# Graph network: a step made of a pair of edge tiles and a node tile

**Profiler page.** The page is one execution under the profiler, slowest core; times in us unless marked ns, Lnnn a source line. Parts: engine busy times, 40 slices in busy tenths (PEclk is TensorE's granted clock), DMA queues, the critical chain, the costliest instruction groups (busy, mean ns, idle before and its releaser), DMA issues. The chain is left out here.

```text
span 1606.9 us, 35011 instructions
## 1 busy us (share of the span) xinstructions
PE 1206.5 (75%) x7647; PEld 930.2 (58%) x7647; DVE 1130.1 (70%) x2899; ACT 551.6 (34%) x1464; POOL 1132.1 (70%) x1142
## 2 busy tenths in 40 slices
PE   3591299898867776709998888874698888888883
PEld 3490177777755554608866666652566666666662
DVE  8898478777766574426665555558488888888887
ACT  2780033333322213003433333321444444444443
POOL 6478777777777755777777777773377777777771
PEclk9795599999999998659999999997699999999997
DMA  7634278887866652419887777772477777776773
GB/s 205 191 99 120 66 231 237 236 234 231 241 180 188 196 132 67 114 36 285 263 243 223 223 223 225 222 202 55 147 217 205 207 209 204 208 208 203 205 204 77
DMA packets 251993, 299.80 MB, mean 187 GB/s; under 512 B 81796, under 2 KB 223476, under 8 KB 251263
## 3 DMA queue, kind: packets, MB, share of 16 engines
q1 hardware_dynamic: 192217, 180.48, 36.2%
q0 software_dynamic: 46800, 113.69, 27.6%
q10 hardware_dynamic: 12906, 4.81, 1.3%
HBM read 224.60 MB, written 74.59 MB: 186 GB/s over the span
## 5 line engine op out<-in xcount | busy, mean ns | idle before, releaser
L236 POOL DMA_INDIRECT ring<-atable_dram,step_src x336 | 359.4, 1070 | 121.8 <-issue 101.2
L236 POOL DMA_INDIRECT ring<-btable_dram,step_src x336 | 319.0, 949 | 105.8 <-issue 87.7
L1455 DVE TENSOR_TENSOR nodes<-bank,nodes 128x260 f32 (+1 forms) x672 | 286.1, 426 | 145.4 <-PE bank L1430 106.7
L1640 POOL DMA_INDIRECT ring<-node_dram,step_src x320 | 310.1, 969 | 97.6 <-issue 83.6
L1367 ACT ACTIVATE work<-bank 128x384 f32<-128x384 f32 x313 | 153.4, 490 | 505.9 <-PE bank L1412 505.9
L1430 PE MATMUL bank<-x_nodes,work 128*128 128x260 f32 x672 | 190.7, 407 | 70.8 <-DVE x_nodes L1471 70.7
L1430 PE MATMUL bank<-ring,work 128*128 (+1 forms) x672 | 206.8, 405 | 48.8 <-issue 29.2
L1690 PE MATMUL bank<-w_comb,ring 128*128 128x256 f32 x672 | 213.6, 400 | 0.2 <-ACT ring L1650 0.2
L1698 PE MATMUL bank<-ring 128*128 128x256 f32 x672 | 200.9, 381 | 0.4 <-ACT ring L1655 0.4
L1411 PE MATMUL bank<-w_edge_comb,work 128*128 128x256 f32 x626 | 187.7, 380 | 0.0
L1650 ACT ACTIVATE ring<-bank 128x128 f32<-128x128 f32 x336 | 93.0, 277 | 242.6 <-PE bank L1685 240.5
(11 more groups left out here) (233 smaller groups left out, 1748.7 us busy)
## 6 DMA issues: line engine op xcount, KB each, us to landing
ring<-parts_dram SPq DMA_DIRECT2D x336, 192.0 KB
parts_dram<-work SPq DMA_DIRECT2D x156, 384.0 KB, 2.9
x_nodes<-in_edge_attr_dram SPq DMA_DIRECT2D x40, 256.0 KB
hot<-in_edge_attr_dram SPq DMA_DIRECT2D x38, 256.0 KB
ring<-atable_dram,step_src POOLq DMA_INDIRECT x336
ring<-btable_dram,step_src POOLq DMA_INDIRECT x336
ring<-node_dram,step_src POOLq DMA_INDIRECT x336
x_nodes<-in_edge_attr_dram SPq DMA_DIRECT2D x40, 128.0 KB
```

Source lines behind the costliest of these rows:

```text
L236: pool.indirect_dma_start(self.ring[:, v % RING, :], None, table_dram, bass.IndirectOffsetOnAxis(ap=k.step_src[:, v:v + 1], axis=0)).then_ ...
L1455: dve.tensor_tensor(to, ps[b], to, ALU.add).then_inc(added, 1)
L1640: pool.indirect_dma_start(node[:, v % RING, :], None, table_dram, bass.IndirectOffsetOnAxis(ap=k.step_src[:, v:v + 1], axis=0)).then_inc(n ...
```

**Timings so far.**

| what | value |
|---|---|
| median of 3 runs (lowest to highest) | 1612.59 us (1609.55 to 1614.81) |
| the profiled execution, time / span | 1608.92 us / 1606.9 us |
| TensorE busy | 1206.5 us, 75% |
| VectorE busy | 1130.1 us, 70% |
| GpSimd busy | 1132.1 us, 70% |
| ScalarE busy | 551.6 us, 34% |
| scatter matmuls of the attention layers in the trace | 195.7 to 600.9 us, 724.7 to 1107.4 us |
| combine matmuls of the edge network | 1155.9 to 1583.0 us |

**Task.**

```python
h = (x @ W).reshape(-1, heads, ch)                       # gat_conv, twice
e = leaky_relu(al_s[src] + al_d[dst], 0.2)
ex = exp(e - segment_max(e, dst)[dst])
alpha = ex / segment_sum(ex, dst)[dst]
out = segment_sum(alpha[:, :, None] * h[src], dst)       # one row of h gathered per edge
...
node_proj = node_h @ W_node + b_node                     # edge network
m1 = node_proj[src] * (dist @ W_dist + b_dist)           # one row gathered per edge
m2 = edge_h @ W_edge + b_edge
m = tanh(concatenate([m1, m2], axis=1) @ W_comb)
h = segment_sum(m, dst)
h = h / norm(h, axis=1, keepdims=True)
```

**Change tried.** A step is now a pair of edge tiles (256 edges) and a node tile. There are 157 pairs and 176 steps; each step has two matmuls that accumulate in PSUM and one addition. A pair is gathered and worked once per layer, in the order of the pairs, and stays in its ring until all of its steps are done; steps read its slot's number from a list into a register of TensorE. In the edge network all operations before the scatter are made for a pair at a time, the messages stay in a ring of 24 pairs, and the last 19 steps only scatter. In the first attention layer the weighting is done in place in the ring. The lists of slots are computed with the others while the edges are prepared (not shown).

```diff
@@ -45,10 +45,14 @@
 FULL_KEY_ROWS = (ET - 1) // KEYS
 PAD_NODE = NPAD - 1
 
-TURN = 16
-STEPS = (ET + NT + TURN - 1) // TURN * TURN
+PAIRS = (ET + 1) // 2
+TILES = 2 * PAIRS
+STEPS = PAIRS + NT - 1
+TURN = 8
 TURNS = STEPS // TURN
-VC = 3
+
+ROLLED = 19
+VC = 2
...
+    def gather(self, k, pool, table_dram, t):
+
+        if t >= BEHIND:
+            self.report(pool, t - BEHIND)
+        pool.indirect_dma_start(self.ring[:, t % (2 * RING), :], None, table_dram,
+                                bass.IndirectOffsetOnAxis(ap=k.tile_src[:, t:t + 1], axis=0)
+                                ).then_inc(self.landing[t % LANDING], 16)
...
+            if t == 2 * RING - SPARE:
                 pool.wait_ge(k.ex_used, 1)
-            if v >= RING:
-                if H > 1:
-                    pool.wait_ge(msg_ready, (v - RING) // 2 + 1)
-                else:
-                    pool.wait_ge(summed, v + 1 - RING)
-            rows.gather(k, pool, table_dram, v)
-        for v in range(STEPS - BEHIND, STEPS):
-            rows.report(pool, v)
+            if t >= 2 * RING and t % 2 == 0:
+
+                pool.wait_ge(summed, t // 2 - RING + NT)
+            rows.gather(k, pool, table_dram, t)
+        for t in range(TILES - BEHIND, TILES):
...
-        def body(it, batch, with_tiles):
+        slot_regs = [pe.alloc_register(f"{name}slot{s}") for s in range(LIST)]
+
+        def body(it, batch):
+            slots = step_list(pe, slot_regs, k.slot, it, RING)
             for s in range(TURN):
                 v, b = TURN * it + s, s % SUMS
...
+                if still(v, tiles):
+                    turn(v, s, it)
...
+                    need = pe.value_load(k.need[0:1, bass.ds(it, 1), s:s + 1].rearrange("a i s -> a (i s)"), min_val=2,
+                                         max_val=TILES)
+                    pe.wait_ge(rows.landed, need)
...
+                pair = rows.pair(slots[s])
+                for n in range(2):
+                    last = pe.matmul(ps[b], onehot[:, s % MSGS, n, :], pair[:, n * cols:(n + 1) * cols],
+                                     start=n == 0, stop=n == 1)
+                last.then_inc(summed, 1)
+                if still(v, tiles):
+                    products(v, s)
...
-                    dve.tensor_scalar(onehot[:, b, :], k.iota_n[0:TE, :], k.step_dst[:, step],
-                                      step_ex[:, step, :].rearrange("p a c -> p (a c)"), ALU.is_equal,
-                                      ALU.mult).then_inc(msg_ready, 1)
+                dst = step_dst[:, step, :].rearrange("p a n -> p (a n)")
+                at_least(dve, summed, v + 1 - MSGS)
+                if H > 1:
+                    dve.tensor_tensor(onehot[:, m, :, :], bcast(k.iota_n[0:TE, :], [[0, 2], [1, P]]),
+                                      bcast(dst, [[1, 2], [0, P]]), ALU.is_equal).then_inc(onehot_ready, 1)
+                    if still(v, PAIRS):
+
+                        pair = rows.pair(TURN * batch + s).rearrange("p (x c) -> p x c", c=D // H + 1)
+                        weights = step_ex.rearrange("p (v n) h -> p v (n h)", n=2)[:, step, :].rearrange("p a x -> p (a x)")
+                        dve.wait_ge(rows.landed, 2 * v + 2)
+                        dve.tensor_tensor(pair, pair, bcast(weights, [[1, 2 * H], [0, D // H + 1]]),
+                                          ALU.mult).then_inc(msg_ready, 1)
+                else:
+                    weights = step_ex.rearrange("p (v n) -> p v n", n=2)[:, step, :].rearrange("p a n -> p (a n)")
+                    for n in range(2):
+                        last = dve.tensor_scalar(onehot[:, m, n, :], k.iota_n[0:TE, :], dst[:, n:n + 1],
+                                                 weights[:, n:n + 1], ALU.is_equal, ALU.mult)
...
+            for t in range(TILES):
+                q, n = t // 2, t % 2
+                if n == 0 and q >= HELD:
+                    pool.wait_ge(gated_ready, q + 1 - HELD)
+                pool.indirect_dma_start(node[:, q % HELD, n, :], None, table_dram,
+                                        bass.IndirectOffsetOnAxis(ap=k.tile_src[:, t:t + 1], axis=0)
+                                        ).then_inc(node_in[q % HELD], 16)
...
+            def turn(v, s):
+                pe.wait_ge(gated_ready, v + 1)
 
                 at_least(pe, turned_out, v - 1)
-                pe.transpose(ps_t[s % 2][:, 0:TE], gated[:, s % 4, :], k.ident[0:TE, 0:TE]).then_inc(turned, 1)
+                for n in range(2):
+                    last = pe.transpose(ps_t[s % 2][:, n, :], gated[:, s % 2, n, :], k.ident[0:TE, 0:TE])
+                last.then_inc(turned, 1)
 
...
+                for n in range(2):
+                    last = pe.matmul(ps_z[s % 2][:, n * D:(n + 1) * D], gated_t[:, s % 2, n, :], k.w_comb1[:, :],
+                                     start=True, stop=True)
+                last.then_inc(combined, 1)
...
             def body(it):
-                for s in range(RING):
-                    v = RING * it + s
-                    if not isinstance(v, int) or v + 1 <= LAST:
-                        turn(v + 1, s + 1, it)
-                    combine(v, s)
-                    if not isinstance(v, int) or v >= 2:
-                        scatter(v - 2, (s - 2) % RING, it if s >= 2 else it - 1)
-
-            rolled(pe, STEPS // RING, body, 2)
-            scatter(LAST - 1, RING - 2, STEPS // RING - 1)
-            scatter(LAST, RING - 1, STEPS // RING - 1)
+                slots = step_list(pe, regs, k.msg_slot, it, MSG_RING)
+                for s in range(TURN):
+                    v = TURN * it + s
+                    if still(v + 1, PAIRS):
+                        turn(v + 1, s + 1)
+                    if still(v, PAIRS):
+                        combine(v, s)
+                    if not isinstance(v, int) or v >= PLACE_LAG:
+                        scatter(v - PLACE_LAG, (s - PLACE_LAG) % TURN, slots[s])
...
             def gate(v, s, it):
...
+                r = s % HELD
+                dve.wait_ge(node_in[r], 32 * it + 32)
+                dve.wait_ge(parts_in[r], 16 * it + 16)
+                at_least(dve, turned, v - 1)
+                dve.tensor_tensor(gated[:, s % 2, :, :], node[:, r, :, :], parts[0:TE, r, :, D:D + HID],
                                   ALU.mult).then_inc(gated_ready, 1)
 
             def add_part(v, s):
                 dve.wait_ge(combined, v + 1)
                 at_least(dve, msg_ready, v - 1)
-                dve.tensor_tensor(z[:, s % 2, :], ps_z[s % 2][:, :], parts[0:TE, s % RING, 0:D],
+                dve.tensor_tensor(z[:, s % 2, :].rearrange("p (n c) -> p n c", n=2),
+                                  ps_z[s % 2].rearrange("p (n c) -> p n c", n=2), parts[0:TE, s % HELD, :, 0:D],
                                   ALU.add).then_inc(z_ready, 1)
 
...
+            def body(it):
+                before = step_list(dve, regs, k.node_tile_before, it, NT)
+                for s in range(TURN):
+                    v = TURN * it + s
+                    if still(v + 1, PAIRS):
+                        gate(v + 1, s + 1, it + (s + 1) // TURN)
+                    if still(v, PAIRS):
+                        add_part(v, s)
+                    place(v, s)
+                    if not isinstance(v, int) or v >= SUM_LAG:
+                        add(v - SUM_LAG, (s - SUM_LAG) % TURN, bass.ds(before[s], 1))
...
-            def body(it):
-                for s in range(RING):
-                    if s % LIST == 0:
-                        before = step_list(dve, regs, k.node_tile_before, RING // LIST * it + s // LIST, NT)
-                    v = RING * it + s
-                    if s % 2 == 0 and (not isinstance(v, int) or v + 2 <= LAST):
-                        gate(v + 2, s + 2, it + (s + 2) // RING)
-                    add_part(v, s)
-                    if s % 2 == 0:
-                        place(v, s)
-                    if not isinstance(v, int) or v >= SUM_LAG:
-                        add(v - SUM_LAG, (s - SUM_LAG) % RING, bass.ds(before[s % LIST], 1))
```

More of the change, by code:

```diff
@@ L61 @@
 ROW = D + 4
-SUM_LAG = 3
+SUM_LAG = 2
+MSG_RING = 24
+PLACE_LAG = 1
+BY_RING, BY_MSG = (205, 13), (171, 12)
+assert all(p * BY_RING[0] >> BY_RING[1] == p // RING and p * BY_MSG[0] >> BY_MSG[1] == p // MSG_RING
+           for p in range(STEPS))
 LIST = 8
@@ L208, in keep_for_all @@
     k.ones3 = k.sb("ones3", [DC + 1, P], BF16)
-    k.ring = k.sb("ring", [P, RING * ROW])
+    k.ring = k.sb("ring", [P, 2 * RING * ROW])
     k.work = k.sb("work", [P, 3900])
-    k.step_ex = k.sb("step_ex", [TE, STEPS * 4])
+    k.step_ex = k.sb("step_ex", [TE, ETP * 4])
     k.bank = [k.ps(f"bank{i}", [P, 512]) for i in range(8)]
@@ L220, in __init__, with report @@
     def __init__(self, k, name, width):
-        self.ring = k.ring[:, 0:RING * width].rearrange("p (s c) -> p s c", c=width)
+        self.width = width
+        self.ring = k.ring[:, 0:2 * RING * width].rearrange("p (s c) -> p s c", c=width)
```

(189 more changed lines are left out.)

223 lines of the change are left out of this document (102 added, 121 removed).

**Estimate beforehand.** It took GpSimd's gathers to pace the attention layers and a serial ring across VectorE and TensorE to pace the changed edge network. 1612.6 + 101 (edge network) - 50 (layers) gave about 1660 us, between 1615 and 1700.

**Effect.** The kernel now needs 2.4% more time.

The kernel after takes 1650.72 us (median of 4 runs, 1649.17 to 1654.9) against 1612.41 us for the kernel before in the same comparison: 1.0242 times as long, 95% interval 1.0216 to 1.0269. The profiled execution, the slowest of the four, has a span of 1653.2 us, 46.3 us more than before.

The account below looks back on a forecast made before the run.

Parts of the forecast that it names:

- gathers saved in the attention layers: Attention layers: 314 gathered tiles instead of 336 take away 31 and 28 us, of which about 50 us were counted.
- a serial ring: Edge network: add_part, place, add, gate, turn, combine in series, 3.2 us a pair against 2.55; stage 529 instead of 428 us.
- Turn and combine of two tiles: Edge network, part of the 3.2 us: 0.87 us for one tile, taken as about 1.4 for two.
- semaphores: Edge network, part of the 3.2 us: handovers between engines, about 0.1 us a pair.
- The register lists: Edge network: loading slot numbers from lists into registers adds about 10 us to the stage.
- The 19 steps at the end that only scatter: End of the edge network: 19 steps that only scatter add about 17 us.
- Its split over the layers: Attention layers: 22 fewer gathers worth 31 us in the first and 28 us in the second.
- TensorE has little slack: Attention layers: 352 matmul pairs instead of 336 plus register loads, so only about 50 of 59 us were counted.
- The way to the other side: Edge network: more overlap, gathers still pacing, 314 taking 400 us, kernel about 1550 us; faster was given 0.15.

**Why the prediction was right.**

It forecast 1660 us, between 1615 and 1700; 1650.72 us were measured. It rested on two terms: gathers saved in the attention layers, and a serial ring (operations of several engines, each of which waits for the one before, in a circle) that appears in the edge network. The ring came about as described. Both terms were put somewhat too high, the ring's by 13 us and the layers' by 9 in the profiled execution, and as they have opposite signs most of that cancelled.

**The main cause.** In the kernel after, VectorE makes the gate of a pair at the start of a step and then waits in the same step for combine, while TensorE's program has the turn of that next pair ahead of combine. Combine therefore releases add_part, after which come place, add and the next gate, and only that gate lets the next turn and combine run. The ring takes 3.08 us in the trace, and the combines stand 3.19 us apart on average. A step needs two gathers, 2.5 us at 1.25 us each, so the stage, which gathers paced before, is paced by the ring: 516.8 us from the first combine to the last scatter against 428.9 us. With only the gate made one step ahead the kernel took 1552.86 us instead of 1650.72, and the steps fell to 2.58 us, just above the 2.5 us of two gathers. With only place put ahead of add_part, which takes 0.33 us out of the ring, the step fell by 0.33 us and the kernel took 1601.06 us. And the kernel before, with nothing but its gate put one step later, took 1768.99 us instead of 1610.53. The order of VectorE's operations alone makes and removes the loss.

**The ring's size.** The prediction added up 3.2 us for it from rows of the kernel before: the spacing of VectorE's operations, and turn and combine of one tile, stretched to two. It measured 3.08 us. Turn and combine of two tiles, with the wait behind them, took 1.34 us (1403.65 to 1404.99) where 1.4 and a share of 0.1 for semaphores had been put. The register lists cost more than the 10 us of the sum: 3.19 - 3.08 is 0.11 us a step, about 17 us over 157 steps, most of it theirs (in the chain of waits, combines eight steps apart start at 1169.35 and 1194.74 us, 25.39 us, where 8 x 3.08 is 24.64; in between the chain holds VectorE's load of the list, L688, with 0.59 us). The 19 steps at the end that only scatter were put at 17 us; from the last combine to the last scatter it was 19.5 us. In all the edge network was forecast at 101 us more and measured at 87.9 more.

**The attention layers.** The prediction counted about 50 of the 59 us that 22 fewer gathers per layer were worth, 31 us in the first layer and 28 in the second. The edge network started 40.7 us earlier in the profiled execution of the kernel after, and 46.6 and 49.6 us earlier in the two variants of it, whose programs are the same up to there; so the term holds within what one execution differs from another. Its split over the layers does not hold. From its first scatter to its last the first layer takes 369.5 us instead of 405.2, 35.7 less, and the second 375.4 instead of 382.7, only 7.3 less; in both variants it is likewise 36 and 8 to 9 us. That the sum came out near 50 is in part luck.

It is the second layer that falls short. The gathers of that layer, before and after:

```profile
L236 POOL DMA_INDIRECT ring<-btable_dram,step_src x336: 942/946/1292, 641.4 to 1101.1; - x168
...
L255 POOL DMA_INDIRECT ring<-btable_dram,tile_src x314: 942/946/6177, 607.3 to 1038.7; - x157
```

Its gathers take 431.4 us instead of 459.7, the 28 us less that were forecast. But its last scatter comes 25.7 us behind its last gather, at 1064.4 us, where it came 6.3 us behind it before. The reason given for counting less, that TensorE has little slack, fits: it is busy for 340.5 of these 375 us, against 333.7 of 382 before. In the first layer too the gathers end first, at 537.7 us, and the scatters at 567.6. TensorE's timeline of the kernel after near that end:

```profile
549.64 0.38 PE L1469 MATMUL bank<-ident,x_nodes 128*128 128x128 f32 x2
549.86 1.04 PE L1500 MATMUL bank<-ring,work 128*128 x4
550.74 0.27 PE L1477 MATMUL bank<-bias,ones 65*128 65x256 bf16 x1
550.85 0.60 PE L1478 MATMUL bank<-w_edge_comb,work 128*128 128x256 f32 x2
551.28 0.38 PE L1479 MATMUL bank<-w_dist_ext,work 65*128 65x128 f32 x2
551.50 0.38 PE L1469 MATMUL bank<-ident,x_nodes 128*128 128x128 f32 x2
```

Step follows step without a gap, 1.86 us each, when the gathers are already done: TensorE's own work ends the layer. In the second layer the last 8 steps are VectorE's: they come every 1.5 to 1.9 us in the trace, with 20 additions of the bias among its work. That these ends are why the second layer gained so little was read from the traces and not tested by a run.

**The way to the other side** that the prediction named, gathers still pacing the edge network, about 1550 us, did not come about in the kernel after, since the ring does not overlap. With the gate a step ahead the kernel took 1552.86 us, close to that sum, but in part by luck: what sets the 2.58 us of a step there is no longer a gather but TensorE's scatter and turn with ScalarE's copy and tanh, whose ring happens to be about as long as two gathers.

**Busy shares pointed elsewhere.** Of 250 us in the middle of the edge network (1200 to 1450 us) VectorE was busy for 210.1 us before and for 133.5 us after, GpSimd for 189.9 and 148.4, TensorE for 219.7 and 191.4. Every engine had less to do per stretch and the stage took longer. The granted clock of that stretch was 1.00, the 2.4 GHz level, in both and in the two variants of the kernel after, so the clock has no part in it. The Trainium skill, Perfetto Trace Analysis, Optimization Strategies, says to optimize the engines that block the critical path when the matmul engine idles waiting for them. This trace agrees on where to look, TensorE waiting for VectorE's gate, but VectorE needed no less work: the same operations in another order were enough.

**What to carry to other kernels.**

When the unit of a software pipeline is made larger, write down for each engine's program how many units each operation runs ahead, and look for a ring that goes through two programs: here a gate's lead of one old step became no lead at all. The length of such a ring is the sum of spacings and handovers in the timeline, and where it exceeds the time of the engine that paces the loop it is the new pace, whatever the busy shares say. Moving an operation that does not need the awaited result ahead of the wait, or making it one unit earlier, added no work here. With place ahead of the wait the worth was its 0.33 us in each of 156 steps, some 50 us; with the gate a step ahead the whole ring went, and the next limit, at 2.58 us a step, set what was gained, 98 us.

**What the runs showed of the hardware that was not expected.**

Reading a list of 8 numbers into registers at the head of 8 steps is not hidden when it lies in a serial ring: eight steps of the kernel after take 25.39 us in its chain of waits, 0.75 us more than eight times the ring's 3.08 us. The handover from one engine to the next was small and steady beside it: 0.06 us from the gate's end to the turn's start, and 0.03 to 0.04 us from combine's end, as the profile models it, to add_part's start.
